# Seating the masked outputs evenly over the column tiles, storing four heads' rows first, and spreading the constant loads of an attention kernel

**Trace summary.** One profiled execution on the slowest core, in us unless ns is written; L12 is line 12 of the kernel. 1 busy time (PEld: TensorE's weight loads), 2 busy tenths in 40 slices (PEclk: granted clock), 3 DMA queues, 4 the chain that ended last, 5 costly groups with the idle time before them and its releaser, 6 DMA issues.

```text
span 2818.6 us, 107129 instructions
## 1 busy us (share of the span) xinstructions
PE 2662.6 (94%) x43752; PEld 1600.2 (57%) x43752; DVE 2070.0 (73%) x5519; ACT 2103.6 (75%) x3769; POOL 898.3 (32%) x1604
## 2 busy tenths in 40 slices
PE   5999999999999999999999999999999999999996
PEld 3666665655555555666666666666644444444444
DVE  6788888722222228888788888878889989999993
ACT  3677776799999996666666666666677878878874
POOL 2212223321303242622541361252135144351321
PEclk7999999999999999999999999999999999999998
DMA  3534232433423342411321241222123123232221
GB/s 113 152 100 118 81 115 80 116 119 113 127 88 121 104 147 57 133 53 57 93 88 50 73 131 50 74 81 70 46 64 107 56 71 98 66 98 68 68 72 32
DMA packets 197218, 250.16 MB, mean 89 GB/s; under 512 B 48292, under 2 KB 113124, under 8 KB 196728
## 3 DMA queue, kind: packets, MB, share of 16 engines
q1 hardware_dynamic: 195288, 241.21, 28.9%
q10 hardware_dynamic: 1440, 2.10, 0.2%
HBM read 132.89 MB, written 100.07 MB: 83 GB/s over the span
## 4 chain that ended last, share of the span: by engine, by line
PE 69%; DVE 20%; issue 5%; ACT 2%; DMA 1%; SPq 1%; POOL 0%; ACTq 0%; DVEq 0%; POOLq 0%
PE ppv L1010 29%; DVE mx L1311 14%; PE ring L867 6%; PE ring L917 6%; PE ring L852 5%; PE ring L878 4%; PE ring L950 3%; PE pm L1050 2%; DVE seen L1295 2%; DVE seen L1306 1%; ACT probs L1167 1%; PE ring L966 1%; PE pm L1035 1%; PE pm L1113 1%; PE pm L1104 1%
## 5 line engine op out<-in xcount | busy, mean ns | idle before, releaser
L1167 ACT ACTIVATE probs<-ring 128x512 f32<-128x512 f32 (+1 forms) x3280 | 1970.1, 682 | 647.0 <-PE ring L867 316.0
L1311 DVE TENSOR_REDUCE mx<-ring 128x1 f32<-128x512 f32 (+2 forms) x2112 | 1284.9, 651 | 226.6 <-PE ring L917 89.3
L1010 PE MATMUL ppv<-probs,values 128*32 128x128 f32 x30208 | 1147.3, 278 | 7.5 <-POOL probs L1590 3.1
L1010 PEld LDWEIGHTS ppv<-probs,values 128*32 128x32 f32 x30208 | 793.1, 109 | 320.1 <-issue 162.9
L1306 DVE CUSTOM_DVE_ANT_0 seen<-ring,low_seen 128x512 f32<-128x512 f32 x576 | 392.9, 682 | 71.8 <-PE ring L917 71.5
L924 PE MATMUL ring<-kst,qst 48*128 48x512 bf16 (+1 forms) x1060 | 361.6, 390 | 34.8 <-DMA kst<-records_k 17.4
L878 PE MATMUL ring<-qst,kst 51*128 51x512 bf16 (+2 forms) x1092 | 345.5, 384 | 4.5 <-ACT probs L1167 3.6
L1560 POOL CAST mparts<-mall 128x8 bf16<-128x8 f32 x192 | 37.0, 193 | 827.6 <-DVE mall L1329 700.8
L917 PE MATMUL ring<-kst,qst 112*128 112x512 bf16 (+3 forms) x768 | 251.5, 328 | 11.8 <-DVE mx L1295 6.7
L1590 POOL TENSOR_SCALAR_AFFINE_SELECT probs<-probs 128x512 f32<-128x512 f32 x128 | 81.6, 638 | 564.0 <-ACT probs L1167 351.3
L867 PE MATMUL ring<-qst,kst 115*128 115x512 bf16 (+3 forms) x768 | 250.9, 327 | 0.0
(11 more groups left out here) (170 smaller groups left out, 3001.9 us busy)
## 6 DMA issues: line engine op xcount, KB each, us to landing
qst<-records_q SPq DMA_DIRECT2D x448, 96.0 KB
heads_out<-osb SPq DMA_DIRECT2D x256, 128.0 KB, 2.0
kst<-records_k SPq DMA_DIRECT2D x320, 96.0 KB
records_k<-parts SPq DMA_DIRECT2D x96, 256.0 KB, 3.2
records_q<-parts SPq DMA_DIRECT2D x90, 256.0 KB, 3.4
kst<-records_k SPq DMA_DIRECT2D x128, 102.0 KB
oT<-heads_out SPq DMA_DIRECT2D x60, 128.0 KB, 2.7
proj<-proj SPq DMA_DIRECT2D x96, 64.0 KB, 2.0
```

What stands on the lines that cost most here:

```text
L1010: mm = pe.matmul(ppv[32 * g:32 * g + 32, c:c + P], values[:, (n // H) % 2, v:v + 32], src[:, at * P:(at + 1) * P], start=u == 0 and qt < 4 ...
L1167: nc.scalar.activation(probs_of(rd.n, u), src, ACT.Exp, scale=1.0 if rd.s == RBF else SCALE).then_inc(s_exp, 1)
L1311: ins = dve.tensor_reduce(mx[:, slot, to:to + 1], bank[:, at * P:(at + nt) * P], AX.X, ALU.max)
```

**Old kernel.**

| | us |
|---|---|
| median of 3 runs | 2823.63 |
| all three | 2823.32, 2823.63, 2838.18 |
| the profiled execution's own time | 2820.36 |
| its span, first to last instruction | 2818.6 |
| masked stage in it, from the first scores to the round of head 64 | 41 to about 575 |

**Reference program.**

```python
qkv = (layernorm(x) @ Wqkv + bqkv).reshape(Bsz, Tlen, 3, H, D)      # H = 16, D = 8
att = einsum('bhqd,bhkd->bhqk', q, k) * SCALE
att = where(i[None, :] >= i[:, None], att, -inf)                    # key >= query is seen
y = einsum('bhqk,bhkd->bhqd', softmax(att), v)
x = x + y @ Wo + bo
```

**Patch.** Three things are changed.

1. **Seats.** `seat(s, qt)` gives column tile and column block of a query tile. In the masked stage the upper four query tiles are mirrored: qt 4, 5, 6, 7 go to column tiles 3, 2, 1, 0. The units' odd tiles (4, 4) and (0, 0) change places between unit 8 and unit 3, so that each of the three batches has three products on each column tile; a head has nine on each. The output projection of the masked stage takes its columns of `oT` by the same function.
2. **First rows.** Of batch 0, rows of the first EARLY = 4 heads are stored by themselves, in twelve DMAs of 64 KB instead of 256 KB, and heads 0 to 2 are loaded after those (s_r0). The rows of the other twelve heads are stored in twelve further DMAs: SyncE issues its six after the loads of heads 0 to 2, ScalarE its six after the first small computations of `pick` and before the first round. The load of head 4 waits for them (s_rec).
3. **Constants.** Fourteen of the constants of the RBF stage and of the first two output projections are issued by ScalarE at its start, as soon as x of batch 0 is there. `others()` starts at round 3 and issues one DMA every four ticks: x of batches 2 and 3, six constants, the sixteen three-row ones one by one, then the rest, up to tick 221 (in round 22), with a semaphore of its own (s_c2) waited for at round 80 by every engine. The fill of `values` with ones (L1404) goes from VectorE to GpSimd, after its fill of `qst`.

```diff
+EARLY = 4
 KQ_UNITS = {
-    MASKED: [[(7, 0, 4, 0)], [(7, 4, 4, 0)], [(6, 0, 4, 0)], [(6, 4, 3, 0), (4, 4, 1, 3)], [(5, 0, 4, 0)],
-             [(5, 4, 2, 0), (1, 0, 2, 2)], [(4, 0, 4, 0)], [(3, 0, 4, 0)], [(2, 0, 3, 0), (0, 0, 1, 3)]],
+    MASKED: [[(7, 0, 4, 0)], [(7, 4, 4, 0)], [(6, 0, 4, 0)], [(6, 4, 3, 0), (0, 0, 1, 3)], [(5, 0, 4, 0)],
+             [(5, 4, 2, 0), (1, 0, 2, 2)], [(4, 0, 4, 0)], [(3, 0, 4, 0)], [(2, 0, 3, 0), (4, 4, 1, 3)]],
...
+def seat(s, qt):
+    g = 3 - qt % 4 if s == MASKED and qt >= 4 else qt % 4
+    return g, qt // 4 * P
...
             def load(n):
-                if n % H == 0:
+                if n == 0:
+                    sp.wait_ge(s_r0, 16 * STORES[0])
+                elif n == EARLY or n % H == 0:
                     sp.wait_ge(s_rec, records_to(n // H))
...
-                            if i or g == 0:
+                            if i:
                                 sp.dma_start(dst[lo:lo + H, e * D:(e + 1) * D], parts[:, part, which[e]]).then_inc(s_rec, 16)
+                            elif g == 0:
+                                sp.dma_start(dst[0:EARLY, e * D:(e + 1) * D], parts[0:EARLY * D, part, which[e]]).then_inc(s_r0, 16)
...
             def others():
-                tick = ROUNDS[1].tick
+                tick = ROUNDS[3].tick
                 def later():
                     nonlocal tick
-                    tick += 2
+                    tick += 4
                     return tick
...
             for n in range(3):
                 load(n)
+            for e in range(6):
+                sp.dma_start(records_k[EARLY:H, e * D:(e + 1) * D], parts[EARLY * D:P, 0, KPARTS6[e]]).then_inc(s_rec, 16)
...
                 for kt, qt, at in tiles:
-                    g, c = qt % 4, qt // 4 * P
+                    g, c = seat(rd.s, qt)
                     mm = pe.matmul(ppv[32 * g:32 * g + 32, c:c + P], values[:, (n // H) % 2, v:v + 32],
                                    src[:, at * P:(at + 1) * P], start=u == 0 and qt < 4, stop=last,
                                    tile_position=(0, 32 * g))
...
-                            act.dma_start(records_q[0:H, e * D:(e + 1) * D], parts[:, 1, QPARTS6[e]]).then_inc(s_rec, 16)
+                            act.dma_start(records_q[0:EARLY, e * D:(e + 1) * D], parts[0:EARLY * D, 1, QPARTS6[e]]).then_inc(s_r0, 16)
...
+            act.wait_ge(s_x[0], 16)
...
+                act.dma_start(dst, src).then_inc(s_c3, 16)
             act.wait_ge(s_c0, NC0[0])
...
+            for e in range(6):
+                act.dma_start(records_q[EARLY:H, e * D:(e + 1) * D], parts[EARLY * D:P, 1, QPARTS6[e]]).then_inc(s_rec, 16)
             for rd in ROUNDS.values():
+                if rd.n == REL_WORK:
+                    act.wait_ge(s_c2, NC2[0])
...
-                        dve.memset(values[:, :, :], 1.0).then_inc(s_dset, 1)
...
             pool.memset(qst[0][:, :, :], 0.0).then_inc(s_set, 1)
+            pool.memset(values[:, :, :], 1.0).then_inc(s_vset, 1)
```

More of the change, by code:

```diff
@@ L509, in build @@
         s_half = sem("s_half")
+        s_vset = sem("s_vset")
+        s_r0 = sem("s_r0")
+        s_c2 = sem("s_c2")
+        s_c3 = sem("s_c3")
         s_cm = sem("s_cm")
@@ L573, in build, with rowb @@
         SETS = 3
-        NCM = [0]
+        NC_ACT = 16 * 14
+        NCM, NC2 = [0], [0]
+        REL_WORK = (REL * B - 2) * H
+        def rowb(v, n=P):
+            return v.rearrange("(o c) -> o c", o=1).to_broadcast([n, v.shape[0]])
         def soft_before(f):
@@ L584, in const0, with const2 @@
                 NC0[0] += 16
+            def const2(dst, src):
+                sp.dma_start(dst, src).then_inc(s_c2, 16)
+                NC2[0] += 16
             def constm(dst, src):
@@ L607, in const_rows @@
                 for slot in range(SLOTS):
[L608 to L614, removed]
+                    sp.dma_start(keys[ROW + BASE:ROW + BASE + 3, slot], k["minus3"].bitcast(BF16)).then_inc(s_kc[s], 16)
                     if s == REL:
@@ L748, in others @@
                     load_x(b)
-                for n, t in enumerate((wq, wk, wv)):
-                    yield later()
[L751 to L761, removed]
+                yield later()
+                const1(wcand, a["L0_ffn_W"].rearrange("e c n -> c e n"))
+                yield later()
+                const1(bcand, a["L0_ffn_b"].rearrange("(o e) n -> o e n", o=1).to_broadcast([P, NOPS, C]))
+                for s, (w, bias) in ((2, ("L1_attn_a_Wo", "L1_attn_a_bo")), (3, ("L1_attn_b_Wo", "L1_attn_b_bo"))):
+                    yield later()
+                    const1(wo[:, s], a[w])
+                    yield later()
+                    const1(bo[:, s], rowb(a[bias]))
+                assert tick < ROUNDS[H - 1].tick
+                for c in (0, ROW):
+                    for slot in range(SLOTS):
+                        yield later()
+                        sp.dma_start(kst[1][c + BASE + 3:c + BASE + 6, slot], k["ones3"].bitcast(BF16)).then_inc(s_kc[RBF], 16)
+                        yield later()
+                        sp.dma_start(qst[1][c + BASE:c + BASE + 3, slot], k["ones3"].bitcast(BF16)).then_inc(s_kc[RBF], 16)
+                small = []
                 for s, n in ((2, "L1_attn_a"), (3, "L1_attn_b")):
@@ L1126, in _ @@
                     pe.wait_ge(s_c1, NC1[0])
+                    pe.wait_ge(s_c3, NC_ACT)
+                if rd.n == REL_WORK:
+                    pe.wait_ge(s_c2, NC2[0])
                 for u in range(rd.slots):
@@ L1534, in _ @@
             for rd in ROUNDS.values():
+                if rd.n == REL_WORK:
+                    dve.wait_ge(s_c2, NC2[0])
                 for u in range(rd.slots):
```

37 lines of the change are left out of this document (26 added, 11 removed).

**Forecast.** Plain rounds were bound by TensorE and VectorE coupled, others by either or ScalarE. Seats 16.4, constants 8.5 and beginning 1 sum to 25.9 us off 2820.36; plus 3.3 for the median, 2797.7, range 2782 to 2811.

**After the run.** The edit saved 1.1% of the run time.

| | us |
|---|---|
| median of 4 runs, changed kernel | 2797.67 (2791.43 to 2803.52) |
| median of 4 runs, kernel before, beside it | 2823.48 (2822.39 to 2838.18) |
| ratio | 0.9893, 95% interval 0.9859 to 0.9926 |
| the profiled execution's own time, after (before 2820.36) | 2795.61 |
| its span (before 2818.6) | 2793.8 |

The change makes the kernel 1.1% faster, and the median is the predicted one.

The account below looks back on a forecast made before the run.

Parts of the forecast that it names:

- Seats, plain rounds: Masked-stage rounds with TensorE and VectorE both nearly full: 7.02 to 6.78 us, 0.24 in each of 30, 7.2 us.
- Nothing in this stretch gets shorter: Plain round, from VectorE's u = 0 to its u = 6 at S + 4.62: no time saved there.
- The other 0.21 ... only lengthens: Plain round, value batch of units 6 to 8: its 0.21 us only lengthens TensorE's wait at u = 5.
- Seats, full rounds: Masked-stage rounds with projections, TensorE alone full: 0.60 us less in each of 11, 6.6 us.
- The other twenty: Masked-stage rounds bound by VectorE or ScalarE, and mixtures: 0.13 us less in each of 20, 2.6 us.
- Constants: Four rounds from 120.44 to 157.66: spreading constants takes back 8.5 of 9.1 us, bounds 4 and 9.5.
- It fits, tightly: SyncE's queue beside batch 1's stores: 37 issues take about 20 us, in 28 ticks of some 21 us.
- The rival that the queue is still late: Masked stage, placing late: constants give 4 us, plain rounds 0.15 each; 2808.5 us, chance 0.15.
- The beginning: Start of the kernel: early stores of four heads' rows gain 1 us, between 0 and 5.1.
- The rival of the falling clock: Masked stage: granted clock falls, 5 us lost in each affected plain round, 2858 us at 12 rounds; chance 0.05.
- TensorE sets every round: Masked stage: VectorE's pauses shrink with TensorE's, all 61 rounds gain 0.63 us; 2776 us, chance 0.12.
- The stores on all engines: Start of the kernel: early stores run on all DMA engines, beginning gains 5 us; 2793.5 us, chance 0.13.

Follow-up runs that it names:

- the pause at u = 6 moved: Changed kernel with the first value batch given after u = 6 instead of u = 5: 2797.34 us, ratio 0.9906 to the kernel before.
- seats alone: Kernel before with only the new seats and exchanged units, stores and constants as before: 2804.68 us, ratio 0.993 to the kernel before.
- the changed kernel's second profile: Changed kernel run once more, unaltered, beside the kernel before: 2801.23 us, ratio 0.9911.
- the queue's order: Changed kernel with masked-stage gathers five ticks later and the last four constants not before tick 250: 2787.85 us, ratio 0.9864; again 2789.83 us, 0.9864.

**Why the prediction was right, and where it wasn't.**

The total was right by luck: errors of its terms, of both signs, cancelled. The kinds of cost that it named were mostly the right ones.

**Seats, plain rounds: right in kind, mis-sized.** Forecast 0.24 a round, measured 0.55; 7.2 us became 16.5. The step that failed is "Nothing in this stretch gets shorter", on VectorE's 2.77 us for five maxima. That row merges five instructions and the gaps between them. TensorE's batch of 1.06 lay in the stretch, and VectorE stood about 0.2 for the unit behind it (u = 3), too shortly for a pause of its own to be shown: the first four maxima start 0.61, 0.60 and 0.80 us apart before, and 0.60, 0.60 and 0.60 after. With a batch of 0.86 the row is 2.54. A further 0.08 came from the end: VectorE's next u = 0 need not wait for the end of L1369, as the prediction had it (S + 6.78), but starts 0.09 after its start (261.74, 261.83). So 6.78 - 0.23 - 0.08 = 6.47. "The other 0.21 ... only lengthens" the wait at u = 5 was wrong for the same reason: that wait is 0.28. The rest of the chain held: pause of 0.45 at u = 6, batches of three times 0.86, VectorE late next at u = 0. And the placing still fits in a plain round: issued at 264.51, it had 3.15 us until the next u = 0 at 267.66. The 2.96 of the earlier trace rows isn't what every placing takes: for the one issued at 417.43 the score followed 2.09 later.

**Seats, full rounds.** 10.12 to 9.54, the forecast 0.60 within 0.02. As a sum 4.9 of 6.6, since some of these rounds also had waits and a lower clock.

**The other twenty.** Forecast +2.6, measured -0.7. The round that VectorE fills (8.77) gains nothing, as the bound said. Fifteen of the twenty gained 0 to 0.41 each, 3.5 together, more than forecast; five got longer, 4.2 together: 8.90 to 11.41, by a longer wait for the placing and the clock; 13.07 to 13.82 and 8.77 to 9.12, both at a clock of 0.81; 8.17 to 8.74, with a wait of 0.82 for ScalarE; and 9.73 to 9.81. The sum had neither the waits nor the clock.

**Constants.** Forecast 8.5, measured 7.5 in their own place and 5.0 net. The step "It fits, tightly" was counted in rounds of 7.02 beside batch 1's stores only. It nearly holds there: waits of 0.64 and 0.84 are left, and rounds of 7.11 and 7.31, where none was to be above 7.1. But the same queue has batch 2's stores later, with the last constants among them, and the gathers, and the shorter rounds make the placing due sooner. The rival that the queue is still late had the right mechanism, in the wrong place.

**The beginning.** Forecast 1, measured 1.9. Four engines, 48 small packets for the twelve stores, and ScalarE's constants hidden (the last is issued at 11.23, its first work is at 15.82). The first load came at 33.89, earlier than the 35.7 that was forecast: 1.9 by the stores, 1.0 because the parts were done sooner (25.10, before 26.06), and of these 2.9 the slower loads took 1.0 back. GpSimd's fill takes 2.06, about the same rate per element.

**The sum.** Up to the REL stage the gain was 29.0, against 25.9. Later stages gave back 4.2 at a lower clock, which the sum had at nothing. The forecast hit because +9.3 in the plain rounds, +0.9 in the beginning and +1.4 in rounds outside the count met -3.5 in the constants, -3.3 in the other twenty, -1.7 in the full rounds and the clock's -4.2: together -1.1. That is by the profiled executions. The median hit to 0.03 because the changed kernel's lies only 2.1 above its profiled time, where 3.3 were added. One addition in the prediction is off as well: its low bound for the seats and the rival of the late queue take 10 for 30 by 0.15 and 6.6, which is 11.1. The rival of the falling clock was too local: no plain round lost its clock, but the kernel as a whole has a slightly lower one.

**The others.** TensorE sets every round (2776): as a total no, and 0.45 of pause stayed. But its mechanism, VectorE's pauses shrinking with TensorE's batches, is what happened in the plain rounds, at the pause that the merged row hid: they gained 0.55 of the 0.63. With the pause at u = 6 moved the round is nearly TensorE's, and gained 0.07 more. The stores on all engines: no, the share is 0.26.

**What to carry to other kernels.**

A merged row of a timeline isn't pure work: look at when its single instructions start before calling it fixed, as short waits hide in it. When rounds get shorter, look again at each in-order queue that serves them, over the whole stage and not only where it was late before, since a DMA that fitted can now be the one that all wait for. And a store of fewer rows lands sooner by much less than its bytes say when it also runs on fewer engines: a quarter of the bytes gave 1.9 of 10.7 us.

**What the runs showed of the hardware.**

- A program on one core scatters with its mean granted clock, by 34 us between 0.983 and 0.968 in ten runs of one kernel. 0.001 of the mean is 5.6 us at 1.2 GHz in 2800, and costs 2.2 us, so each us at 1.2 GHz costs 0.4; the stretch of 24 us above gives 0.41.
- The eleven profiles have fourteen waits of 2.2 to 3.5 us of TensorE for a placing. At eleven of them the clock fell (the rounds at 0.84, 0.85 and 0.70 are three), at three it didn't (one is the 2.35 in the changed kernel's round from 295.18, which is at 1.00). Behind VectorE's 1.84 in the round of 13.07 it stayed at 1.00 in the kernel before, and fell in the same round, of 13.82, in the changed one. So a stop of such length is no sure sign, and no condition for a fall is shown.
- A plain round of seats alone went from 6.47 to 13.29 us with one late placing, 3.46 of it the wait. The round with the gathers took 12.88 us in the changed kernel's second profile and 8.39 with the queue's order, 2.41 of it the wait. About half is the wait, the rest comes with the lower clock (0.61 and 0.60).
- Float32 products on four column tiles take 0.21 us for each product on the fullest one; 12 products evenly seated took 0.86, where 5, 4 and 3 on the fullest took 1.28, 1.06 and 0.86.
